# A graph network's three convolutions: 16-bit edge counts and two rounded-fp32 products in place of one fp32 product

## The diff under test

The counts are stored as unsigned 16-bit integers, four buckets in one store, and cast to 32 bits on arrival, a part by VectorE and a part by ScalarE. Each layer's table is split by its bits into a head and a rest, both marked as rounded fp32 (float32r), and each window's product is one matmul with either. Up to HOT = 24 blocks of 128 sources by 128 targets that have over 4096 edges are listed in the prologue (which now also counts the edges of each such block), gathered from the stored matrix in `finish2_table3`, and their excess is multiplied and added on its own in each layer, whether or not such blocks exist. The last windows of buckets lie in four PSUM banks of 448, 448, 448 and 224 columns, so ScalarE copies them with two instructions. The sum X + h moves from `convolve` to `finish2_table3`.

```diff
+UNIT = HI_EACH * P
+SPREAD = STRIP // TYPES
+A_RING, C_RING = 4, 3
+EXACT = 1 << 12
+MOST = (1 << 16) - 1
+HOT = E // (EXACT + 1)
+HEAD = -EXACT
...
+            def target_hots(k):
...
+                v.tensor_tensor(hot_w[:, k % 4, 0:n * NW].rearrange("p (c b) -> p c b", b=NW), bcast_last(at_target[:, c0:c0 + n], NW),
+                                bcast_mid(S_.numbers, n), ALU.is_equal)
...
                 for k in counted_with(w):
+                    target_hots(k)
                     S_.hots(v, k)
...
+            def count_blocks(k):
+                n = len(S_.columns(k))
+                for j in range(n):
+                    m = pe.matmul(bank[0:NW, 4, 128:128 + NW], hot_w[:, k % 4, j * NW:(j + 1) * NW], S_.hot_of(k, j), start=False, stop=True,
+                                  skip_group_check=True)
+                return m
...
+        @block.gpsimd
+        def _(pool):
+            rows = D["adjacency"].rearrange("k g p (r n) -> (k g p r) n", n=P)
+            for i in range(HOT):
+                pool.indirect_dma_start(out=blocks[:, i, :], out_offset=None, in_=rows,
+                                        in_offset=bass.IndirectOffsetOnAxis(ap=K["hot_row"][:, i:i + 1], axis=0)).then_inc(K["hot_in"], 16)
...
+            def count_held():
+                v.wait_ge(K["hot_in"], 16 * HOT)
+                link(v.tensor_copy(exact[:, :, :], blocks))
+                link(v.tensor_reduce(held[:, :], exact[:, :, :], AX, ALU.add))
+                v.nop().then_inc(q["held"], 1)
...
+            def find_lost():
+                v.wait_ge(q["held_sum"], 1)
+                link(v.tensor_tensor(lost[:, :], K["hot"][:, 3, :], p_d[:, P:P + HOT], ALU.subtract))
...
+                v.tensor_tensor(blocks, beyond[:, :, :], bcast_last(K["hot"][:, 0, :], P), ALU.mult)
...
+                w, part = b // TYPES, b % TYPES
+                at = counts[:, w % STAGES, :, part * SUB:(part + 1) * SUB]
                 pairs = act.value_load(regs[REG_PE:REG_PE + 1, ENDS + b:ENDS + b + 1], min_val=1, max_val=VT)
                 act.wait_ge(q["product"], pairs)
-                wait(act, stored[b % STAGES], 16 * (b // STAGES))
-                act.activation(counts[:, b % STAGES, :].rearrange("p (c n) -> p c n", c=4), cells[:, b % 2, :, 0:BANK_COLS], ACT.Copy).then_inc(q["taken"], 1)
+                wait(act, stored[w % STAGES], 16 * (w // STAGES))
+                act.activation(at[:, 0:3 * BANK_HIGHS, :].rearrange("p (c h) d -> p c h d", c=3),
+                               cells[:, b % 2, 0:3, 0:BANK_COLS].rearrange("p c (h d) -> p c h d", d=SUB), ACT.Copy)
+                act.activation(at[:, 3 * BANK_HIGHS:HI, :], cells[:, b % 2, 3, 0:JOINT - 3 * BANK_COLS].rearrange("p (h d) -> p h d", d=SUB),
+                               ACT.Copy).then_inc(q["taken"], 1)
                 act.wait_ge(q["taken"], b + 1)
-                act.dma_start(D["adjacency"][b // STRIP, :, :, b % STRIP * UNIT:(b % STRIP + 1) * UNIT].rearrange("g p c -> p g c"),
-                              counts[:, b % STAGES, :].rearrange("p (g c) -> p g c", g=HI_GROUPS)).then_inc(stored[b % STAGES], 16)
+                if part == TYPES - 1:
+                    act.dma_start(D["adjacency"][w // SPREAD, :, :, w % SPREAD * UNIT:(w % SPREAD + 1) * UNIT].rearrange("g p c -> p g c"),
+                                  counts[:, w % STAGES, :, :].rearrange("p (g h) n -> p g (h n)", g=HI_GROUPS)).then_inc(stored[w % STAGES], 16)
                 act.activation(cells[:, b % 2, 0:2, 0:BANK_COLS], empty[:, 0:2, :], ACT.Copy).then_inc(q["half_cleared"], 1)
                 act.activation(cells[:, b % 2, 2:4, 0:BANK_COLS], empty[:, 2:4, :], ACT.Copy).then_inc(q["cleared"], 1)
...
+    def split_of(k):
+        return 1 if len(highs[k]) == 1 else (1 if k == 0 else 2)
...
+        high, low = s.sb("high", [P, HI, H]), s.sb("low", [P, HI, H])
+        more = s.sb("ring", [P, A_RING - 2, SPREAD * UNIT], U16)
+        cast = s.sb("cast", [P, C_RING, SPREAD * UNIT])
+        head = s.sb("head", [P, HI_EACH * H])
+        fetched, excess = s.sb("fetched", [P, 2, PLACES, H]), s.sb("excess", [P, 2, PLACES, P])
...
+            for layer in range(LAYERS):
+                pool.wait_ge(q["lowered"], HI_GROUPS * (layer + 1))
+                pool.wait_ge(q["raised"], HI_GROUPS * (layer + 1))
+                pool.memset(T[:, 0:HI, :], 0.0).then_inc(q["blank"], 1)
+                for i in range(0, HOT, PLACES):
...
+                    pool.tensor_copy(excess[:, z, :, :], blocks[:, i:i + PLACES, :])
+                    for j in range(PLACES):
+                        o = pool.tensor_tensor(fetched[:, z, j, :], flat(high[:, ds(hot[j], 1), :]), flat(low[:, ds(hot[j], 1), :]), ALU.add)
+                    o.then_inc(q["fetched"], 1)
...
+            def cast_part(layer, k, g):
+                if len(highs[k]) <= split_of(k):
+                    return
+                load = loads_before(layer, k, g)
+                act.wait_ge(arrived[load % A_RING], 16 * (load // A_RING + 1))
+                wait(act, q["used"], load - C_RING + 1)
+                at = slice(split_of(k) * UNIT, len(highs[k]) * UNIT)
+                act.activation(cast[:, load % C_RING, at].bitcast(F32R), ring[load % A_RING][:, at], ACT.Copy).then_inc(q["cast_a"], 1)
...
+            def raise_high(layer, g):
...
+                act.activation(high[:, HI_EACH * g:HI_EACH * (g + 1), :].rearrange("p w h -> p (w h)").bitcast(F32R), head[:, :], ACT.Copy).then_inc(
+                    q["raised"], 1)
...
+            def lower(layer, g):
...
+                v.tensor_scalar(head[:, :].bitcast(I32), table.bitcast(I32), HEAD, None, ALU.bitwise_and).then_inc(q["headed"], 1)
...
+                v.tensor_tensor(at.bitcast(F32R), table, head[:, :], ALU.subtract).then_inc(q["lowered"], 1)
...
+            def cast_part(layer, k, g):
+                load = loads_before(layer, k, g)
+                v.wait_ge(arrived[load % A_RING], 16 * (load // A_RING + 1))
+                wait(v, q["used"], load - C_RING + 1)
+                at = slice(0, split_of(k) * UNIT)
+                v.tensor_copy(cast[:, load % C_RING, at].bitcast(F32R), ring[load % A_RING][:, at]).then_inc(q["cast_v"], 1)
...
+            def place(layer):
+                v.wait_ge(q["blank"], layer + 1)
...
+                        v.wait_ge(q["chosen"], (layer * HOT + i) // PLACES + 1)
+                    at = flat(T[:, ds(windows[i % PLACES], 1), :])
+                    n = layer * HOT + i
+                    wait(v, q["placed"], n)
+                    v.tensor_tensor(at, at, p_c[:, i // PLACES % 2, (i % PLACES) * P:(i % PLACES + 1) * P], ALU.add).then_inc(q["placed"], 1)
...
+                if k == 1 and g == 1:
+                    place(layer)
+                if g == 2 and n:
+                    scale(n - 1)
+                if k == 0 and g < HI_GROUPS - 1:
+                    lower(layer, g)
...
-            def strip(layer, k):
+            def strip_part(layer, k, g):
+                n, load, width = layer * STRIPS + k, loads_before(layer, k, g), widths[k]
+                at = p_o[:, n % 2, 0:width]
+                if g == 0:
+                    wait(pe, q["scaled"], n - 1)
+                if k == 0:
+                    pe.wait_ge(q["lowered"], layer * HI_GROUPS + g + 1)
+                    pe.wait_ge(q["raised"], layer * HI_GROUPS + g + 1)
+                pe.wait_ge(q["cast_v"], load + 1)
+                wait(pe, q["cast_a"], cast_by_act(*following(layer, k, g)))
+                counts = cast[:, load % C_RING, 0:len(highs[k]) * UNIT].rearrange("p (c h n) -> p c h n", h=HI_EACH, n=P)
+                for h in range(HI_EACH):
+                    for part in (high, low):
+                        m = pe.matmul(at, part[:, HI_EACH * g + h, :].bitcast(F32R), counts[:, :, h, :].bitcast(F32R),
+                                      start=(g == 0 and h == 0 and part is high), stop=False)
+                m.then_inc(q["used"], 1)
...
-                for g in range(HI_GROUPS):
-                    unit = n * HI_GROUPS + g
-                    pe.wait_ge(arrived[unit % A_RING], 16 * (unit // A_RING + 1))
-                    blocks = ring[:, unit % A_RING, 0:width // SUB * UNIT].rearrange("p (b h d) -> p b h d", h=HI_EACH, d=SUB)
-                    for h in range(HI_EACH):
-                        m = pe.matmul(at, table[:, HI_EACH * g + h, :], blocks[:, :, h, :], start=(g == 0 and h == 0), stop=False)
-                    m.then_inc(q["freed"], 1)
...
+            def choose(layer):
+                for i in range(HOT):
+                    if i % PLACES == 0:
+                        pe.wait_ge(q["fetched"], (layer * HOT + i) // PLACES + 1)
+                        wait(pe, q["placed"], layer * HOT + i - PLACES)
+                    at = p_c[:, i // PLACES % 2, (i % PLACES) * P:(i % PLACES + 1) * P]
```

(148 more changed lines are left out.)

169 lines of the change are left out of this document (131 added, 38 removed).

## The computation

```python
h = jnp.maximum(_layernorm(x, axis=-1), 0.0)
src = jnp.concatenate([edge_index[0], loops])
dst = jnp.concatenate([edge_index[1], loops])
deg = jax.ops.segment_sum(jnp.ones_like(dst, dtype=x.dtype), dst, num_segments=num_nodes)
dis = jnp.where(deg > 0, jax.lax.rsqrt(deg), 0.0)
norm = dis[src] * dis[dst]
# _gcn_conv: segment_sum((x @ W)[src] * norm[:, None], dst) + b
h = jax.nn.relu(_gcn_conv(h, W1, b1, src, dst, norm, num_nodes))
h = jax.nn.relu(_gcn_conv(h, W2, b2, src, dst, norm, num_nodes))
out = _gcn_conv(h, W3, b3, src, dst, norm, num_nodes)
x = x + out + h_in
```

## Where the time went without the edit

| what | value |
|---|---|
| median of 3 runs | 7555.73 us (7551.47 to 7557.19) |
| the profiled execution: its span | 7560.2 us |
| TensorE matmuls, busy | 5575.4 us, 74% |
| VectorE busy | 4061.6 us, 54% |
| ScalarE busy | 2141.0 us, 28% |
| GpSimd busy | 3994.6 us, 53% |
| HBM read / written | 704.92 / 229.93 MB |

### One profiled run, no edit

How to read it: one execution, slowest core, us unless ns; L and a number is a source line. 1 busy time by engine, 2 the same in 40 slices (tenths; PEclk the granted TensorE clock), 3 DMA queues, 4 the chain that set the end, 5 groups by cost and what they waited for, 6 DMA issues and landing times. The chain is left out here.

```text
span 7560.2 us, 116690 instructions
## 1 busy us (share of the span) xinstructions
PE 5575.4 (74%) x27324; PEld 3606.0 (48%) x27324; DVE 4061.6 (54%) x12809; ACT 2141.0 (28%) x5048; POOL 3994.6 (53%) x3993
## 2 busy tenths in 40 slices
PE   6757627789958288775665654566667899999999
PEld 4336416778844144333554554334345544444444
DVE  9997925566653799776666666556664200000000
ACT  0001103444512136776667674001121000000000
POOL 7777767777767577721777773777772000000000
PEclk9877869999969699998767676878888999999999
DMA  1003322222230135665222223222224688787887
GB/s 47 3 3 92 96 58 55 55 55 55 55 97 6 34 96 177 200 212 173 53 53 53 53 53 60 55 66 77 84 89 154 248 293 292 288 291 285 299 301 265
DMA packets 448788, 941.57 MB, mean 125 GB/s; under 512 B 107141, under 2 KB 338553, under 8 KB 415482
## 3 DMA queue, kind: packets, MB, share of 16 engines
q1 hardware_dynamic: 120126, 568.59, 21.2%
q0 software_dynamic: 126848, 163.25, 10.2%
q10 hardware_dynamic: 201276, 203.32, 8.2%
HBM read 704.92 MB, written 229.93 MB: 124 GB/s over the span
## 5 line engine op out<-in xcount | busy, mean ns | idle before, releaser
L201 POOL DMA_INDIRECT edge_rows<-tab,edge_slots x832 | 810.2, 974 | 525.3 <-DMA edge_slots<-slots_s 272.0
L2254 PE MATMUL conv_p_o<-conv_ring,acc_acc 128*128 128x512 f32 (+1 forms) x2548 | 1040.1, 570 | 12.9 <-DMA conv_ring<-adjacency 12.9
L208 POOL DMA_INDIRECT slots_s<-source_pays,source_row_s x782 | 847.9, 1084 | 338.7 <-issue 249.8
L2134 PE MATMUL adj_cells<-adj_hot_joint,adj_hot_low 128*128 128x392 bf16 x3920 | 743.8, 333 | 346.1 <-SPq L2080 247.9
L1878 PE MATMUL edge_cells<-edge_hot,edge_own 128*128 128x256 f32 x1960 | 664.2, 481 | 396.3 <-DVE edge_own L1859 388.1
L1826 POOL DMA_INDIRECT edge_rows<-tab,all_slots x784 | 766.7, 978 | 349.9 <-issue 237.1
L577 POOL DMA_INDIRECT slots_d<-all_slots,pro_row_d x782 | 760.8, 973 | 266.0 <-issue 246.5
L982 POOL DMA_INDIRECT all_x<-tab_src,all_slots x784 | 742.3, 947 | 254.0 <-issue 238.6
L2254 PEld LDWEIGHTS conv_p_o<-conv_ring,acc_acc 128*128 128x128 f32 x2548 | 468.7, 191 | 567.0 <-issue 554.8
L1878 PEld LDWEIGHTS edge_cells<-edge_hot,edge_own 128*128 128x128 f32 x1960 | 414.8, 230 | 645.6 <-issue 589.3
L2134 PEld LDWEIGHTS adj_cells<-adj_hot_joint,adj_hot_low 128*128 128x128 bf16 x3920 | 377.4, 96 | 712.3 <-issue 565.0
(11 more groups left out here) (426 smaller groups left out, 9084.9 us busy)
## 6 DMA issues: line engine op xcount, KB each, us to landing
conv_ring<-adjacency SPq DMA_DIRECT2D x252, 1792.0 KB, 7.4
adjacency<-adj_counts ACTq DMA_DIRECT2D x196, 784.0 KB
sums<-edge_sums ACTq DMA_DIRECT2D x49, 512.0 KB, 2.8
fin_sums<-sums SPq DMA_DIRECT2D x49, 512.0 KB, 4.4
edge_rows<-tab,edge_slots POOLq DMA_INDIRECT x832, 2.5
tab_src<-all_x SPq DMA_DIRECT2D x50, 260.0 KB
tab_dst<-acc_acc SPq DMA_DIRECT2D x50, 260.0 KB, 2.1
acc_acc<-tab_dst SPq DMA_DIRECT2D x50, 260.0 KB
```

The source lines that it names most:

```text
L201: pool.indirect_dma_start(out=rows[:, slot, j, :], out_offset=None, in_=table[:, :], in_offset=bass.IndirectOffsetOnAxis(ap=index, axis=0) ...
L208: pool.indirect_dma_start(out=D["slots_s"][:, :], out_offset=bass.IndirectOffsetOnAxis(ap=K["row_s"][:, c:c + 1], axis=0), in_=K["pays"][: ...
L2134: m = pe.matmul(cells[:, ds(half, 1), c, 0:BANK_COLS].rearrange("p a c -> p (a c)"), hot_low[:, j % HOTS, :], hot_joint[:, j % HOTS, c * B ...
L2254: m = pe.matmul(at, table[:, HI_EACH * g + h, :], blocks[:, :, h, :], start=(g == 0 and h == 0), stop=False)
```

## A guess before measuring

The prediction took TensorE to bound the convolutions: their stage falls from about 1630 us to about 1025 us, 605 less, with 20 us and 30 us given back elsewhere. Predicted 7000 us, range 6880 to 7150.

## On the chip

Faster: a run takes 8.9% less time than it did.

The changed kernel takes 6880.63 us (median of 4 runs, 6879.62 to 6882.68) against 7555.73 us: 0.9109 of the time before, 95% interval 0.9096 to 0.9122, that is 675 us less. The profiled execution spans 6878.8 us against 7560.2 us, 681 us less.

A forecast was written before the change was run, and what follows sets the result against it.

The forecast's parts named there:

- One pass for a rounded matmul: Convolutions: a rounded 512-column matmul takes 0.215 us, half an fp32 record; two per window make the 252 full loads 757 us.
- The transfers just under TensorE's need: Convolutions: loads shrink to 896 KB, 236 MB in all, taking 780 us at 302 GB/s, just below TensorE's time.
- Casts hidden: Convolutions: casting each load costs VectorE about 1.9 us and ScalarE 1.7 us, and stays hidden.
- The correction for large counts: Each layer of the convolutions: TensorE waits behind the first strip for GpSimd, 38 us a layer, 114 us in all.
- Splitting the tables, start and tail 45: Convolution stage: splitting the tables, the start and the tail together add 45 us.
- small matmuls 110: Convolutions: short strips, self loops and turns, at 0.122 us a record of 128-column matmuls, add some 110 us.
- The building of the counts 20 us longer: Building of the counts: an extra ScalarE copy for 196 buckets partly delays it, costing 20 us.
- The last normalization 30 us longer: Last normalization stage: ten passes over 3072 elements cost 30 us.
- The prologue's count, hidden behind GpSimd's scatters: Prologue: the added count has slack behind GpSimd's scatters; no size was given.

## Afterwards

### Why the prediction was right in its main step and off in other terms

The main cause of the measured outcome, 6881 us after 7556 us, is that TensorE needs about half as long for a window's product: two rounded matmuls of 0.2266 us each, 0.453 us, where one fp32 matmul took 0.858 us. A strip (the sums of 512 targets over 49 windows of sources) went from 42.06 to 22.35 us, and there are 36 full strips: 710 us, more than the whole gain of 675 us. With the fp32 matmul put back, and the 16-bit counts and casts kept, the kernel took 7600 us, 0.5% or 41 us above the kernel before (1.0054 of it, 1.0034 to 1.0074).

The prediction said: bound by TensorE, so the faster product is the gain; about 7000 us, 6880 to 7150. The direction, the cause and the size in the large hold. That the range holds is luck: the median, 6880.63 us, lies 0.6 us above its lower end and 119 us below the likeliest case, and the fastest of the four runs, 6879.62 us, lies below it. By its steps:

- **One pass for a rounded matmul, half of one fp32 record, 0.215 us, 757 us for the full loads.** Half of an fp32 record (an fp32 matmul leaves two in the trace) is nearly right, the size a little small: 0.2266 us, so 252 x 14 x 0.2266 = 799 us, 42 us more. Reading the counts contiguously did not change it (6887 us, the same 12.71 us for 56 matmuls). A full fp32 product of 512 columns took 0.858 us and a rounded one 0.2266 us, both at full clock, a ratio of 3.8. The Trainium skill, "FP8 and Floating Point Precision", section "TensorE Precision Notes", names four passes through the array for true fp32, and a reduced form that truncates fp32 as it is read; the ratio is near four passes to one, and no run here counts the passes themselves.
- **The transfers just under TensorE's need, 780 us at 302 GB/s.** They did not bind, as forecast, but the room was far greater. 302 GB/s was what TensorE asked for, not what the queue could give: with 1568 KB a load in place of 896 KB the transfers bound the stage at 415 GB/s, and the kernel took 7020 us; with half the matmuls left out, 6635 us, again at up to 413 GB/s. So the smaller counts are worth something only beside the faster matmul: 139 us for three quarters of the saved bytes. With all of them put back a strip moves 7 x 1.835 MB and 0.26 MB of scales, 31.6 us at 415 GB/s against 24.08 us: an estimate of 270 us for 36 strips. The Trainium skill, "HBM Reference", section "Specifications (TRN2)", gives about 425 GB/s for a core that streams alone; the 415 GB/s here are within 3% of it.
- **Casts hidden.** Right: VectorE 1.09 us and ScalarE 1.71 us a load, beside 3.17 us of TensorE, and both idle while they wait for TensorE. VectorE's cast from 16-bit ran at 0.61 ns an element, not the 1.07 ns that an fp32 row of two operands shows. ScalarE's 0.94 ns an element was read from a mean over six operations of 1024 elements and one of 256; the six take 1.06 us each, 1.03 ns an element, which gives 1.85 us, so that the forecast of 1.7 us met the 1.71 us is luck.
- **The correction for large counts, 38 us a layer, 114 in all.** The mechanism is right, TensorE stands behind the first strip of each layer; the size is nearly three times too large. With the correction left out of the layers, the convolutions took 917 us from their first matmul to the end, where the changed kernel takes 958: it costs 41 us, some 13 us of standing in each layer and 2 us at the lower clock behind it in the second. Two things failed in this term. GpSimd's work was priced too high: it takes 20 us in the second layer; an addition is 0.45 us, a cast 0.50 us and a round of four operations 1.69 us, where 0.57 us or more was taken for each operation, 2.28 us a round, with register loads on top. And it was put on TensorE's path as a whole, while the clearing of the table (5.3 us) and the first round run under the first strip, and the rounds overlap with the matmuls and additions of the round before. In the second and third layer VectorE's 24 additions, 1.85 us for a round of three, set the 13 us; in the first layer GpSimd's rounds are on the chain.
- **Splitting the tables, start and tail 45, small matmuls 110.** What is left of the stage's 965 us (from the first load to the end) after 799 us of products and 41 us of correction is 125 us, where 155 were reckoned. What each of the parts took was not tried.
- **The building of the counts 20 us longer.** Wrong in sign: the stages before the first gather of `edges1` end 26 us earlier, 24 of them by this stage (its matmuls run over 918 us where they ran over 942; 916 to 918 us in all the runs with the change). ScalarE's operations on a bucket do last longer (1.29 + 0.35 us for the copies where 1.48 us stood, 0.92 + 0.90 us for the clearing where 0.83 + 0.81 us stood), but three of four store issues on its queue are gone, and one kept the clearing 0.44 us behind the copy. Where buckets follow each other without a wait, they come 3.27 us apart without a store and were 3.43 us apart before. VectorE, which is busy for 627 of the 700 us from 2600, waited less for TensorE's matmuls (136 us against 155). Which part of the change gave the 26 us was not tried; it stays open.
- **The last normalization 30 us longer, for ten passes over 3072 elements.** 14 us: a part of the ten passes ran while TensorE still mixed the bases' sums, and three of them, the cast, the bit mask and the comparison, took 1.75 or 1.76 us each and not 3.3 us.
- **The prologue's count, hidden behind GpSimd's scatters.** Nearly so: the last of these scatters starts at 1097.5 us where it started at 1094.1, 3 us later.

Together: 42 us more in the products, 73 us less in the correction, 30 us less in the small parts, 46 us less in the building and 16 us less in the normalization make 123 us less, close to the 119 us between 7000 us and the measured time. Of these the correction is the largest.

### What to carry to other kernels

Where fp32 matmuls fill TensorE and one operand consists of small whole numbers, the other operand can be split by its bits into two parts that are both marked as rounded fp32; two such products took 0.453 us here where the fp32 product took 0.858. How exact the two parts together are was not measured on its own. Nothing on the transfers' side gave such a gain: with the halved bytes and the fp32 matmul the kernel took 7600 us. Halving the bytes beside a saturated TensorE wins nothing by itself, but it is what lets the next gain through: ask after each gain how far the second bound is, and find it by making that bound worse, not from the rate at which it runs while another engine sets the pace. A chain of small operations on several engines that overlap is priced by its slowest link and by what of it runs under other work, not by the sum.

### What the runs showed of the hardware that was not expected

- A rounded fp32 matmul of 512 columns costs 0.2266 us from start to start at full clock, 0.012 us more than half of an fp32 record (0.4292 us), whether it reads its columns contiguously or in four stretches.
- The changed kernel's loads of counts ran at 279 GB/s with a DMA share of 0.80, which by proportion leaves room up to 349 GB/s (an estimate, 279 / 0.80); yet with 1568 KB a load the same queue moved 415 GB/s with a share of 1.02. Here the share understated the room that was left.
- VectorE cast 1792 16-bit integers a partition to rounded fp32 in 1.09 us, and GpSimd added two tiles of 128x128 in 0.45 us.
- A stop of 13 us in which TensorE did only small matmuls was followed in the second layer by a granted clock of 0.50 for some 5 us, where the matmuls came 0.427 us apart instead of 0.2266; in the first layer, behind a stop as long, the clock stayed at 1.00.
